# Layer norm, transposes and first key products of the input, staged anew ahead of the first attention scores

### What is the reference?

```
# x: 2048 tokens x 256, 16 heads of 128
def attn(x):
    q, k, v = heads(x @ w_qkv)
    probs = softmax(q @ k.T / sqrt(128), axis=-1)
    values = einsum('bhqk,bhkd->bhkd', probs, v)     # v times the column sums of probs
    return merge(values) @ w_o
x = x + layernorm(attn(layernorm(x)))
x = x + layernorm(ffn(layernorm(x)))                 # ffn: ternary weights, 256 -> 1024 -> 256, gelu
```

### What does the change do?

The five batches of input tiles are now 2, 2, 4, 4 and 4 tiles. DVE takes statistics and a negated mean (`neg_mean`); POOL multiplies it by `rstd` into `shift`; ACT normalises each tile as `rstd * x + shift`. PE transposes the first four pairs of tiles, then multiplies the first 512 tokens into keys and queries of head 0, and goes on with transposes and key products in turns; the last key product of head 0 comes between the first scores. The order of ACT's, DVE's and POOL's work follows that. The key products of head 0 use two PSUM banks by turns in place of four, and a first key product waits for `k_lo_done` of the one two before it.

The diff, cut to its core (new semaphore and tile declarations are left out):

```diff
-    XB = 4
-    BT = TILES // XB
+    BATCHES = [range(0, 2), range(2, 4), range(4, 8), range(8, 12), range(12, 16)]
+    XB = len(BATCHES)
+    BT = 4
...
+        ps_first_keys = [ps_s[:, 4, :], ps_s[:, 5, :]]
...
             for b in range(XB):
-                sp.dma_start(acc[:, b * BT:(b + 1) * BT, :], x_tiles[b]).then_inc(x_loaded[b], 16)
+                tiles = slice(BATCHES[b].start, BATCHES[b].stop)
+                sp.dma_start(acc[:, tiles, :], x_tiles[:, tiles, :]).then_inc(x_loaded[b], 16)
...
# POOL
-            for b in range(XB):
-                inverse_deviation(b, slice(b * BT, (b + 1) * BT))
-
+            def input_scales(b):
+                tiles = slice(BATCHES[b].start, BATCHES[b].stop)
+                inverse_deviation(b, tiles)
+                pool.wait_ge(ln_rstd, b + 1)
+                pool.tensor_tensor(shift[:, tiles], neg_mean[:, tiles], rstd[:, tiles], ALU.mult).then_inc(shift_ready, 1)
+
+            input_scales(0)
+            input_scales(1)
+            input_scales(2)
             split_keys(0)
+            input_scales(3)
             split_queries(0)
-            pool.wait_ge(xn_ready, XB)
+            input_scales(4)
+            split_keys(1)
+            pool.wait_ge(xn_ready, TILES)
             pool.memset(acc[:, :, :], 0.0).then_inc(acc_zeroed, 1)
-            split_keys(1)
...
# PE
-            pe.wait_ge(const_made, 4)
-            for g in range(TILES // 2):
-
-                pe.wait_ge(xn_ready, g // 2 + 1)
+            def turn_input(g):
+                pe.wait_ge(xn_ready, 2 * g + 2)
                 need(pe, xt_lo_done, g - 3)
...
-            pe.wait_ge(wk_split, 1)
-            for c in range(BANKS):
-
-                pe.wait_ge(xt_lo_done, max(2 * c + 2, 4 + c + 1))
-                project(ps_s[:, c, :], wk_hi[:, 0], wk_lo[:, 0], c).then_inc(k_ready, 1)
+            def first_keys(c):
+                pe.wait_ge(xt_lo_done, 2 * c + 2)
+                need(pe, k_lo_done, c - 1)
                 if c == 0:
-                    pe.wait_ge(wq_split, 1)
-                    project(ps_x[:, 1, :], wq_hi[:, 0], wq_lo[:, 0], 0).then_inc(q_ready, 1)
+                    pe.wait_ge(wk_split, 1)
+                project(ps_first_keys[c % 2], wk_hi[:, 0], wk_lo[:, 0], c).then_inc(k_ready, 1)
+
+            def first_queries():
+                pe.wait_ge(wq_split, 1)
+                project(ps_x[:, 1, :], wq_hi[:, 0], wq_lo[:, 0], 0).then_inc(q_ready, 1)
+
+            pe.wait_ge(const_made, 4)
+            turn_input(0)
+            turn_input(1)
+            turn_input(2)
+            turn_input(3)
+            first_keys(0)
+            first_queries()
+            turn_input(4)
+            turn_input(5)
+            first_keys(1)
+            turn_input(6)
+            turn_input(7)
+            first_keys(2)
...
                 if r == 0 and bank == 1:
+                    if not inner:
+                        first_keys(3)
                     queries(h, 1)
...
# ACT
-            for g in range(TILES // 2):
+            def normalise_tiles(b, first, stop):
+                act.wait_ge(shift_ready, b + 1)
+                for t in range(first, stop):
+                    act.activation(xn[:, t, :], acc[:, t, :], ACT.Identity, bias=shift[:, t:t + 1],
+                                   scale=rstd[:, t:t + 1]).then_inc(xn_ready, 1)
+
+            def split_input(g):
                 act.wait_ge(xt_ready, g + 1)
...
+            normalise_tiles(0, 0, 2)
+            normalise_tiles(1, 2, 4)
+            split_input(0)
+            normalise_tiles(2, 4, 6)
+            split_input(1)
+            normalise_tiles(2, 6, 8)
+            split_input(2)
+            normalise_tiles(3, 8, 10)
+            split_input(3)
+            normalise_tiles(3, 10, 12)
+            first_keys(0)
+            queries(0, 0, ps_x[:, 1, :])
+            split_input(4)
+            normalise_tiles(4, 12, 14)
+            split_input(5)
+            normalise_tiles(4, 14, 16)
+            first_keys(1)
+            split_input(6)
+            split_input(7)
+            first_keys(2)
+            first_keys(3)
...
# DVE
-            def normalise_input(b):
-                dve.wait_ge(ln_rstd, b + 1)
-                for t in batch[b]:
-                    ins = normalise(xn[:, t, :], acc[:, t, :], t)
-                ins.then_inc(xn_ready, 1)
...
+                tiles = BATCHES[b]
+                averages(tiles, lambda t: acc[:, t, :])
+                dve.tensor_scalar(neg_mean[:, tiles.start:tiles.stop], mv[:, tiles.start:tiles.stop, 0], -1.0, None, ALU.mult)
+                add_eps(tiles)
...
+            input_stats(0)
+            input_stats(1)
+            input_stats(2)
+            input_stats(3)
+            split_input(0)
+            split_input(1)
+            input_stats(4)
+            split_input(2)
+            split_input(3)
+            first_keys_lo(0)
+            queries_lo(0, 0, ps_x[:, 1, :])
+            split_input(4)
+            split_input(5)
+            first_keys_lo(1)
+            split_input(6)
+            split_input(7)
+            first_keys_lo(2)
...
-                maxima(0, range(4))
+                maxima(0, (0, 1))
+                if not inner:
+                    first_keys_lo(3)
+                maxima(0, (2, 3))
                 row_max(h, 0)
```

More of the change, by code:

```diff
@@ L159, in sandwich_block @@
         neg_half = sb("neg_half", [P, BT])
+        neg_mean = sb("neg_mean", [P, TILES])
+        shift = sb("shift", [P, TILES])
         abs_piece = sb("abs_piece", [P, 2 * FFN_PIECES])
@@ L217, in sandwich_block @@
         ln_step = sem("ln_step")
+        shift_ready = sem("shift_ready")
         xn_ready = sem("xn_ready")
@@ L285, in sandwich_block @@
         y_stored = sem("y_stored")
-        x_tiles = x_in.rearrange("(b t p) d -> b p t d", b=XB, p=P)
+        x_tiles = x_in.rearrange("(t p) d -> p t d", p=P)
         x_chunks = x_in.rearrange("(c t p) d -> c p t d", t=2, p=P)
@@ L780, in turn_chunk @@
             def turn_chunk(c):
-                pe.wait_ge(xn_ready, XB + c + 1)
+                pe.wait_ge(xn_ready, TILES + c + 1)
                 need(pe, tr_lo_done, c - 1)
@@ L908, in last_values, with first_keys @@
                 act.activation(last_v[c][0], product_space("w", LAST, c), ACT.Copy).then_inc(last_v_hi_done, 1)
[L910 to L913, removed]
+            def first_keys(c):
+                keys(0, c, ps_first_keys[c % 2])
+            normalise_tiles(0, 0, 2)
[19 more added lines that the diff above has]
+            first_keys(3)
             def buffer_free(h, r):
@@ L1042, in _, with averages @@
             ln_steps = 0
-            def variances(sets, tiles, src, wait_src=None):
+            def averages(tiles, src):
                 nonlocal ln_steps
@@ L1055, in variances, with add_eps, input_stats @@
                 dve.wait_ge(ln_step, ln_steps)
+            def add_eps(tiles):
                 a, b = tiles[0], tiles[-1] + 1
                 dve.tensor_scalar(var_eps[:, a:b], mv[:, a:b, 1], LN_EPS, None, ALU.add).then_inc(ln_var, 1)
+            def variances(sets, tiles, src):
+                averages(tiles, src)
+                add_eps(tiles)
             def normalise(dst, src, t):
                 return dve.tensor_scalar(dst, src, mv[:, t, 0:1], rstd[:, t:t + 1], ALU.subtract, ALU.mult)
-            batch = [list(range(b * BT, (b + 1) * BT)) for b in range(XB)]
-            def normalise_input(b):
-                dve.wait_ge(ln_rstd, b + 1)
-                for t in batch[b]:
-                    ins = normalise(xn[:, t, :], acc[:, t, :], t)
-                ins.then_inc(xn_ready, 1)
-            for b in range(XB):
+            def input_stats(b):
                 dve.wait_ge(x_loaded[b], 16)
@@ L1104, in last_values_lo, with first_keys_lo @@
                 dve.tensor_tensor(lo, product_space("w", LAST, c), hi.bitcast(F32), ALU.subtract).then_inc(last_v_lo_done, 1)
[L1106 to L1109, removed]
+            def first_keys_lo(c):
+                keys_lo(0, c, ps_first_keys[c % 2])
+            input_stats(0)
[15 more added lines that the diff above has]
+            first_keys_lo(2)
             def sum_magnitudes(i):
```

### What does the profiler show before the change?

How to read it: one execution, slowest core, us unless ns; L and a number is a source line. 1 busy time by engine, 2 the same in 40 slices (tenths; PEclk the granted TensorE clock), 3 DMA queues, 4 the chain that set the end, 5 groups by cost and what they waited for, 6 DMA issues and landing times.

```text
span 1294.4 us, 18845 instructions
## 1 busy us (share of the span) xinstructions
PE 1250.7 (97%) x6362; PEld 990.0 (76%) x6362; DVE 1072.0 (83%) x2271; ACT 1011.6 (78%) x1969; POOL 991.7 (77%) x619
## 2 busy tenths in 40 slices
PE   5899999999999999999999999999999999997997
PEld 4667878778787878787787878787877877786997
DVE  7887878888887878788888878787888888787896
ACT  2788888788888878887888888788878888884442
POOL 4489988878787888888787878888887868482554
PEclk9999999999999999999999999999999999998999
DMA  3273646455363645364553636453645536463000
GB/s 114 73 168 79 130 90 123 98 107 112 81 130 67 127 93 111 79 122 101 104 111 82 131 68 125 94 105 84 127 94 103 106 75 130 103 142 115 10 26 33
DMA packets 70087, 128.46 MB, mean 99 GB/s; under 512 B 34732, under 2 KB 55084, under 8 KB 57320
## 3 DMA queue, kind: packets, MB, share of 16 engines
q0 software_dynamic: 14944, 103.82, 39.1%
q1 hardware_dynamic: 55048, 23.46, 7.1%
HBM read 21.23 MB, written 6.41 MB: 21 GB/s over the span
## 4 chain that ended last, share of the span: by engine, by line
PE 73%; ACT 12%; DVE 9%; issue 4%; POOL 1%; DMA 0%; POOLq 0%; ACTq 0%; DVEq 0%
PE ps_s L571 46%; PE ps_x L571 26%; DVE qmax L1134 4%; ACT probs L937 3%; ACT probs L941 3%; ACT probs L950 3%; ACT pool_sum L950 2%; DVE stats L1048 1%; DVE v_lo L1099 1%; DVE acc L1294 1%; ACT v_hi L899 1%; POOL rstd L415 1%; ACT c_row L959 1%; DVE probs L1060 0%; POOL hid_lo L544 0%
## 5 line engine op out<-in xcount | busy, mean ns | idle before, releaser
L1134 DVE TENSOR_REDUCE qmax<-ps_s 128x1 f32<-128x512 f32 x1024 | 684.3, 686 | 147.4 <-PE ps_s L571 145.3
L937 ACT ACTIVATE probs<-ps_s,negmax 128x512 f32<-128x512 f32 x512 | 348.5, 690 | 168.9 <-DVE negmax L1138 168.9
L493 POOL TENSOR_TENSOR pool_sum<-probs,pool_sum 128x2048 f32<-128x2048 f32 x95 | 448.0, 4716 | 33.4 <-ACT probs L950 33.3
L571 PE MATMUL ps_s<-k_hi,q_hi 128*128 128x512 f32 x1024 | 413.1, 403 | 8.7 <-ACT probs L937 5.3
L571 PE MATMUL ps_s<-k_lo,q_hi 128*128 128x512 f32 x1024 | 400.1, 391 | 0.0
L571 PE MATMUL ps_s<-k_hi,q_lo 128*128 128x512 f32 x1024 | 399.8, 390 | 0.0
L941 ACT ACTIVATE probs<-ps_s,negmax 128x1024 f32<-128x1024 f32 x256 | 288.0, 1125 | 0.0
L571 PEld LDWEIGHTS ps_s<-k_hi,q_hi 128*128 128x128 f32 x1024 | 192.1, 188 | 95.2 <-ACT probs L941 34.2
L479 POOL TENSOR_SCALAR probs<-probs,rinv 128x2048 f32<-128x2048 f32 x95 | 192.8, 2029 | 72.4 <-DVE rinv L1148 71.9
L571 PEld LDWEIGHTS ps_s<-k_hi,q_lo 128*128 128x128 f32 x1024 | 192.2, 188 | 41.9
L571 PEld LDWEIGHTS ps_s<-k_lo,q_hi 128*128 128x128 f32 x1024 | 192.7, 188 | 30.6
(11 more groups left out here) (181 smaller groups left out, 2042.2 us busy)
## 6 DMA issues: line engine op xcount, KB each, us to landing
dma_sum<-probs POOLq DMA_DIRECT2D x95, 1024.0 KB, 7.2
w_quantised<-quantised POOLq DMA_DIRECT2D x14, 256.0 KB, 2.7
ffn_raw<-in_w SPq DMA_DIRECT2D x9, 256.0 KB, 4.0
acc<-in_x SPq DMA_DIRECT2D x4, 512.0 KB, 5.4
wq_raw<-in_w_qk SPq DMA_DIRECT2D x16, 128.0 KB, 2.5
wk_raw<-in_w_qk SPq DMA_DIRECT2D x16, 128.0 KB, 2.5
wv_raw<-in_w_v SPq DMA_DIRECT2D x16, 128.0 KB, 2.1
wo_raw<-in_w_o SPq DMA_DIRECT2D x16, 128.0 KB, 2.0
```

Of the source, the lines that this page charges most:

```text
L493: pool.tensor_tensor(pool_sum[:, :], probs[:, buffer(h, u), :], pool_sum[:, :], ALU.add).then_inc(pool_added, 1)
L571: ins = pe.matmul(ps, a, b, start=first and i == 0, stop=last and i == n - 1)
L937: act.activation(probs[:, buffer(h, r), bank * BANK:(bank + 1) * BANK], score_bank(r, bank), ACT.Exp, bias=negmax[:, r % 2:r % 2 + 1], sca ...
L1134: dve.tensor_reduce(qmax[:, r % 2, bank:bank + 1], score_bank(r, bank), AX_X, ALU.max).then_inc(qmax_done, 1)
```

### How long did it take before?

| what | value |
|---|---|
| time, median of 3 | 1296.27 us (1294.81 to 1296.38) |
| the profiled execution's own time | 1296.25 us |
| its span in the trace | 1294.4 us |
| PE busy | 1250.7 us, 97% |
| DVE busy | 1072.0 us, 83% |
| ACT busy | 1011.6 us, 78% |
| POOL busy | 991.7 us, 77% |
| share of the chain that ended last | PE 73%, ACT 12%, DVE 9%, issue 4% |
| mean granted clock of PE | 0.994 |

### What happened to the run time?

The edit hardly moved the run time (-0.32%).

| what | before | after |
|---|---|---|
| time, median (7 executions each) | 1296.38 us | 1292.1 us (1291.66 to 1292.66) |
| ratio of the times | | 0.9968, 95% interval 0.9956 to 0.9979 |
| the profiled execution's own time and span | 1296.25, 1294.4 us | 1291.9, 1289.8 us |
| first row maximum of head 0 (start) | 35.23 us | 31.39 us |
| first row maximum of head 1 | 102.91 us | 98.68 us |

The change takes 4.3 us off the time, 0.32%.

The account below looks back on a forecast made before the run. Ahead of the first scores DVE was taken as the bound. Heads starting some 5 us earlier gave 1296.3 - 5 = 1291.3 us, range 1288 to 1294.8; a possible 0.5 to 1.5 us for slow matmuls was not in the sum.

Parts of the forecast that it names:

- DVE is the bound, and the change takes 6.9 us off it: Ahead of the first scores: DVE is busy almost without a gap from 4.7 us; losing 6.9 us alone would bring little.
- The first 512 tokens are done near 16.5 us: Ahead of the scores: four pairs transposed and split near 13.5 us, keys and queries of the first 512 tokens near 16.5.
- the last pair is split near 23.5: Input preparation: the last pair of tiles is split near 23.5 us, where before all splits were done at 24.4.
- the third key product starts near 22.5: TensorE ahead of the scores: two key products and the query product, 4.1 us, already done; the third starts near 22.5 us.
- the first row maximum comes near 30.3: From 22.5 us: three products of 1.36, four score banks of 0.68, about 1 us of DVE; 30.3 us against 35.23.
- the overlap: TensorE ahead of the scores: 4.1 us of key and query products done during preparation; heads start some 5 us earlier.
- The slow start of TensorE: TensorE's work comes in pieces, and its first matmuls are slow after idling; this may cost 0.5 to 1.5 us.
- ScalarE's 0.4 us a tile: Normalisation ahead of the scores: the change puts about 0.4 us a tile on an idle ScalarE.
- What follows is unchanged and should move as a block: Everything after the heads' start: unchanged, so it should move as a block with the start some 5 us earlier.
- The new queue orders lock in turns: Slower case: queues wait on each other, eight rounds each adding some 1 us; first maximum 38 us, time 1299; slower: 0.04.

### Why was the prediction right, and which sizes were off?

**Outcome and main cause.** Forecast were 1291.3 us (1288 to 1294.8) and a faster kernel; measured were 1292.1, or 4.3 us less than before (0.9968 of it, 0.9956 to 0.9979). The main cause of the gain is the order of TensorE's work: key and query products that had stood behind all transposes now run between them, while the later tiles are still being prepared. With this order alone, the batches and the normalisation as they had been, the first row maximum moved from 35.23 to 30.04 us and the time was 1290.68 us against 1295.86 of the kernel before on the same chip. With the order undone and the other two parts kept, the first row maximum was at 33.73 and the time at 1295.35 us, 0.9997 of before (0.9987 to 1.0007). Undoing the order took back both the turns and the late place of the last key product; which share is whose was not measured.

**"DVE is the bound, and the change takes 6.9 us off it."** The bound was read rightly, and the forecast put little of the gain on the relief. The runs give even less: with the 16 normalisations back on DVE the first row maximum was at 31.10 us, against 31.39 and 30.91 in two profiles of the changed kernel, and with large batches it was at 30.04 with DVE normalising and at 30.01 with ScalarE. ScalarE's queue had become the chain in place of DVE's, so the relief only changed which queue TensorE waits for. Without the new order, relief and small batches together still brought 1.50 us in the stage (35.23 to 33.73). The parts do not add up: 1.50 and 5.19 alone, 3.84 together.

**"The first 512 tokens are done near 16.5 us, the last pair is split near 23.5, the third key product starts near 22.5, the first row maximum comes near 30.3."** Measured were 19.5, 25.5, 23.55 and 31.39. The last pair was split 1 us later than before the change (24.45), not 0.9 earlier; that cost nothing, as only the last key product needs it and that one stands behind the first scores. The gain came from the overlap alone, as the forecast had it. Its size in the stage, 3.84 us and not 5, was missed by 1.1 us:

- *The slow start of TensorE was named as a cost of 0.5 to 1.5 us but left out of the sum, and was 1.9.* The first key and query products took 4.64 us in place of 2.72. Idle transposes put in front took 0.85 us off these products and 0.99 off the first row maximum, though they covered the gaps only up to 10.6 us.
- *The small first batches had no price in the forecast, and they cost.* Tiles 4 to 7 landed at 7.78 us, where before their statistics had begun at 6.52, and TensorE idled 2.91 us ahead of their transposes. With four large batches restored and nothing else altered, the first row maximum came at 30.01, which is 1.38 us earlier than in the first profile of the changed kernel and 0.90 earlier than in the second. This is largely the same cost as the slow start and must not be added to it: of the 1.38 us, 1.24 is that the first key and query products took 3.40 us in place of 4.64, and 0.13 that they began earlier. The time shows no such gain: 1292.25 us with large batches.

ScalarE's 0.4 us a tile was a little short too: 1.09 us for a pair of tiles, 0.49 from one start to the next, 594 ns each.

**"What follows is unchanged and should move as a block."** It did. The lead was 3.84 us at the first row maximum, 4.22 from row block 13 of head 0 on, 4.14 at the last one of the last head, and 4.3 in the medians. That 0.5 us more came behind the first row maximum brought the time nearer to the forecast than the stage was. No step of the forecast foresaw this; it is luck. Most of it is one operation at row block 13 that was 0.4 us longer in the profile of the kernel before.

**"The new queue orders lock in turns."** This way to a slower kernel did not come about, but a small form of it is in the trace: ScalarE waited 0.65 us for the first key product and 1.47 for the query product while the shift of the last four tiles was ready from 17.1 us on, and took up their normalisation at 20.53. Normalising these tiles ahead of the two copies wasn't tried.

### What carries over to other kernels?

Ahead of a steady stretch that TensorE bounds, count how much of TensorE's own work stands behind the last piece of preparation, and move what needs only the early pieces in between; at the first row maximum that was worth 5.2 us here, whichever of the two engines normalised. Moving element-wise work from the bounding engine to an idle one helps only as long as the second doesn't become the chain itself. Price every part of a combined change by itself: one of these three carried the gain, one was neutral within 0.3 us, and one cost 0.9 to 1.4 at the first row maximum and nothing that the time shows.

### What did the runs show of the hardware?

**TensorE's clock.** In the changed kernel matmuls of 512 columns started 0.43 us apart from 15.12 to 18.53 us and 0.23 apart from 18.91 on: 512 columns in 0.43 us are 1.2 GHz, the lower of TensorE's two levels; the 0.23 us belong to the upper one, 2.4 GHz. TensorE had idled 7.23, 2.91 and 0.35 us ahead of its first transposes. For the stretch from 0 to 17 us the windows of the changed kernel print a granted clock of 1.00; the spacing of the matmuls is what shows the level there. In the kernel with idle transposes the fall was recorded: 0.57 from 13 to 17 us, behind idle times of 1.59 and 0.81 us. The Trainium skill, page "TensorE: Matmul & The Clock Gate", section "What's actually happening", says that the slow clock is the default state and that activity releases it; by that rule idle work ahead should speed up the transposes, and the trace agrees: 0.66 us against 1.12.

**Falls of the clock later on.** The code behind the last row maximum is the same in all kernels, but it took 129.2 us before, 128.7 after and 130.0 with the order alone, so some 0.8 us of an earlier start was lost there. The windows of the changed kernel and of the order alone, 1196 to 1202 us:

```profile
1196.00:1202.00 6.00, 4.40 (x35) 4.20 (x36) 5.83 (x13) 0.82 (x2) 3.38 (x4) 1.00 0.00 0
```

```profile
1196.00:1202.00 6.00, 5.55 (x34) 5.58 (x35) 5.83 (x13) 0.00 (x0) 3.56 (x4) 0.72 0.00 0
```

The order alone has a granted clock of 0.72 there, where the changed kernel has 1.00. That this is what took the 0.8 us is not shown: from the last row maximum to the end the mean granted clock was 0.95 with the order alone and 0.97 in the changed kernel, but 0.94 in the kernel before, which was shorter there than the order alone. All the other altered kernels also show one stretch of about half clock in head 0 (0.50 to 0.71 from 44 to 47 us; with the order undone 0.54 from 47 to 50), and their leads are 0.31 to 0.37 us smaller at row block 11 than at the first; neither profile of the changed kernel shows the one or the other. A microsecond won early can so be partly lost later, and differences under 1 us between such kernels say little of the part that was changed.

**Loads of x.** From 4 to 7 us the changed kernel's loads moved 159, 283 and 264 GB/s, in its second profile 283, 235 and 240, those of the kernel before 383, 348 and 349, with the same 2 MB and the same rows of 1 KB; only the first 1 MB is cut in three loads in place of two. The DMA share was 0.83 to 0.92 in the first of these profiles, against 1.09 to 1.11 before. Why is left open.

**DVE and GpSimd.** A DVE operation on two columns took 2.17 us before and 1.77 after, ending 0.03 and 0.02 us behind a GpSimd operation on 2048 columns that had begun earlier. The Trainium skill, "GPSIMD Engine Reference", section "1. Specifications", states that the two engines share SBUF interfaces and contend when a DVE instruction is in a 2-port mode or has two SBUF inputs; the pair of ends agrees with contention, and no run here shows whether this instruction is of such a form. The 0.4 us at row block 13 lie in this DVE operation (2.17 against 1.77 us), and 0.30 of them in the GpSimd operation that it ends with (2.28 against 1.98).
